# Reordering VectorE and GpSimd work inside the steps of an fp8 attention stage

### What does this kernel compute?

```python
x = x + _L1_xattn_ref(_layernorm(x, axis=-1), ctx_2048, ...)

def _L1_xattn_ref(hidden_states, cond, ...):
    ln_out = _ln(hidden_states, ln_w, ln_b)
    q = _fp8_linear_pertensor(ln_out, wq, wq_scale, q_in_scale).reshape(b, s, g, hpg, d)
    q = _ln(q, qln_w, qln_b)
    k = _fp8_linear_pertensor(ln_out, wk, wk_scale, k_in_scale).reshape(b, s, g, d)
    k = _ln(k, kln_w, kln_b)
    v = _fp8_linear_pertensor(ln_out, wv, wv_scale, v_in_scale).reshape(b, s, g, d)
    core = _gqa(q, k, v).reshape(b, s, nh * d)
    ...
    xout = _gqa(qx, kx, vx).reshape(b, s, nh * d)
    cat = jnp.concatenate([core, xout], axis=-1)
    catq = _div_clamp_fp8(cat, proj_smooth)
    return jnp.einsum('bsi,oi->bso', catq, wproj) * (proj_in_scale * proj_w_scale)
```

### What was edited?

On VectorE the sums of block u - 2 (a reciprocal that the division waits for) move from the head of the step to behind the third rounding pass; the maxima come first, the first rounding pass stands ahead of the scaling of the early heads, and the squares of the late heads come after the output add. On GpSimd the factors of the late heads now come ahead of the division, and those of the early heads ahead of the gathers.

```diff
@@ def dve(self, v): for w in self.steps()
             rounding = self.round_c(v, u - 5) if self.on(u - 5) else iter(())
-            late = [x for x in self.late(w - 1) if self.kind(x) == "N"]
-            if self.on(u - 2):
-                self.sums(v, u - 2)
             if self.on(u - 1):
                 self.maxima(v, u - 1)
+            next(rounding, None)
             for x in self.early(w - 1):
                 self.scale_heads(v, x)
             next(rounding, None)
-            for x in late:
-                self.head_squares(v, x)
             for x in self.made.get(w - 1, []):
                 if x[1] == "o":
                     self.add(v, x)
+            late = [x for x in self.late(w - 1) if self.kind(x) == "N"]
+            for x in late:
+                self.head_squares(v, x)
             next(rounding, None)
-            next(rounding, None)
+            if self.on(u - 2):
+                self.sums(v, u - 2)
             self.prepare(v, w)
             for x in self.early(w):
                 self.head_squares(v, x)
@@ def pool(self, g): for w in self.steps()
             u = w - self.PRE
-            if self.on(u - 2):
-                self.divide(g, u - 2)
             for x in self.late(w - 1):
                 if self.kind(x) == "N":
                     self.head_factors(g, x)
+            if self.on(u - 2):
+                self.divide(g, u - 2)
+            for x in self.early(w):
+                self.head_factors(g, x)
             for j in range(TOP_K):
                 b = self.batch(w, self.GATHERED[j])
                 if b is not None:
                     self.combine.gather(g, self.rows, b, j)
-            for x in self.early(w):
-                self.head_factors(g, x)
```

### Where does the old version spend its time?

One profiled execution on the slowest core, in us unless ns is written; L12 is line 12 of the kernel. 1 busy time (PEld: TensorE's weight loads), 2 busy tenths in 40 slices (PEclk: granted clock), 3 DMA queues, 4 the chain that ended last, 5 costly groups with the idle time before them and its releaser, 6 DMA issues. The chain is left out here.

```text
span 2208.8 us, 41312 instructions
## 1 busy us (share of the span) xinstructions
PE 1898.0 (86%) x12949; PEld 1183.0 (54%) x12949; DVE 1711.3 (77%) x4078; ACT 1376.0 (62%) x3527; POOL 987.7 (45%) x1285
## 2 busy tenths in 40 slices
PE   5999889999859999999999998698488666888878
PEld 3444355666536777777777776465244234333335
DVE  4899849465479999999999987565687676788855
ACT  0677722244148999899988997232266665577753
POOL 4444200344276666566665542432874353334210
PEclk7899959999989999999999999699599778799999
DMA  6577630488340000000100002542797311677610
GB/s 152 136 171 180 150 100 9 150 246 273 118 77 16 22 25 23 18 23 23 22 20 18 4 4 71 180 127 81 210 252 214 108 37 32 146 189 180 158 46 39
DMA packets 258373, 223.66 MB, mean 101 GB/s; under 512 B 36607, under 2 KB 237970, under 8 KB 257906
## 3 DMA queue, kind: packets, MB, share of 16 engines
q1 hardware_dynamic: 234866, 179.26, 30.1%
q0 software_dynamic: 12240, 32.39, 5.7%
q10 hardware_dynamic: 11056, 9.38, 1.3%
HBM read 142.50 MB, written 79.32 MB: 100 GB/s over the span
## 5 line engine op out<-in xcount | busy, mean ns | idle before, releaser
L3612 POOL TENSOR_TENSOR f_hr<-f_hr,half_pow 128x4 f32<-128x4 f32 x192 | 209.4, 1090 | 254.7 <-DVE f_hr L3432 253.4
L966 ACT ACTIVATE a_PT<-bank 128x512 f32<-128x512 f32 x384 | 214.4, 604 | 82.4 <-PE bank L720 74.7
L852 DVE TENSOR_REDUCE a_nm<-bank 128x2 f32<-128x512 f32 x384 | 242.4, 682 | 24.9 <-PE bank L713 22.6
L713 PE MATMUL bank<-a_stack_k,a_stack_q 57*128 57x256 bf16 (+1 forms) x768 | 164.9, 298 | 81.3 <-DVE a_nm L852 45.1
L3305 PE MATMUL bank<-f_cut_w,f_zc 128*128 128x512 f16 x768 | 200.3, 385 | 15.0 <-DVE f_raw L3442 9.1
L3525 ACT ACTIVATE f_Pm<-bank,f_nmax 128x128 f32<-128x128 f32 x512 | 182.6, 384 | 23.1 <-DVE f_nmax L3447 21.8
L966 ACT ACTIVATE f_cut_w<-bank 128x512 f32<-128x512 f32 x256 | 141.7, 600 | 51.5 <-PE bank L720 40.9
L852 DVE TENSOR_REDUCE spare<-bank 128x2 f32<-128x512 f32 x256 | 162.3, 680 | 8.1 <-PE bank L713 6.6
L720 PE MATMUL bank<-a_stack_q,a_stack_k 60*128 60x256 bf16 (+1 forms) x768 | 156.5, 284 | 6.1 <-ACT a_PT L966 5.6
L3537 ACT ACTIVATE f_cb<-bank,f_rsmooth 128x128 bf16<-128x128 f32 x512 | 148.5, 388 | 19.0 <-PE bank L3265 16.7
L3560 ACT ACTIVATE f_sq<-bank 128x512 f32<-128x512 f32 x192 | 117.5, 612 | 62.7 <-PE bank L3305 32.1
(11 more groups left out here) (419 smaller groups left out, 4923.2 us busy)
## 6 DMA issues: line engine op xcount, KB each, us to landing
o<-a_sums SPq DMA_DIRECT2D x32, 512.0 KB
cut<-a_parts SPq DMA_DIRECT2D x64, 192.0 KB
cut<-a_parts SPq DMA_DIRECT2D x96, 128.0 KB
m_w<-in_w SPq DMA_DIRECT2D x32, 368.0 KB
moe_out<-m_oe ACTq DMA_DIRECT2D x32, 256.0 KB
cut<-spare SPq DMA_DIRECT2D x32, 192.0 KB, 3.6
cut<-spare SPq DMA_DIRECT2D x48, 128.0 KB, 2.7
spare<-cut SPq DMA_DIRECT2D x32, 192.0 KB, 3.7
```

Source lines behind the costliest of these rows:

```text
L713: x = t.matmul(ps[:, n * D:(n + 1) * D], self.stack_q[rows, i, slot, n * P:(n + 1) * P], self.stack_k[rows, i, slot, :], start=True, stop= ...
L852: v.tensor_reduce(self.nm[:, g % 2, :, at % self.J, at // self.J], self.k.bank[h % 3][:, :].rearrange("p (n m) -> p n m", n=2), AX.X, ALU. ...
L966: a.activation(self.PT[:, h % 8, :, :].rearrange("p m n -> p (m n)"), self.k.bank[3 + h % 3][:, :], ACT.Exp).then_inc(self.a_exp.sem, 1)
L3612: g.tensor_tensor(f, f, self.k.half_pow[:, 0:self.HPB], ALU.pow).then_inc(self.g_hr.sem, 1)
```

### How long did it take before?

| | |
|---|---|
| time, median of 3 (lowest, highest) | 2210.57 us (2200.76, 2213.55) |
| profiled execution: its time, its span | 2210.57 us, 2208.8 us |
| TensorE matmul busy, whole span | 1898.0 us (86%) |
| VectorE busy | 1711.3 us (77%) |
| ScalarE busy | 1376.0 us (62%) |
| GpSimd busy | 987.7 us (45%) |
| first and last division of the stage (L3606) start at | 657.9 and 1353.8 us |
| granted TensorE clock, 700 to 1300 us | 1.00 of full speed |

### Did it help?

The edit cost 0.81% of the run time.

The changed kernel took 2224.44 us (median of 10 runs, 2216.5 to 2237.68), the kernel before 2208.68 us on the same chip (10 runs, 2198.2 to 2217.44): a ratio of 1.0081 with a 95% interval of 1.0055 to 1.0107. It is slower by 16 us, by the medians.

A forecast was written before the change was run, and what follows sets the result against it. TensorE and VectorE together bound the fp8 attention stage. The first-pass and squares gains less the give-back left about 12 us VectorE relief; TensorE limits, so 8 us was taken: 2210.6 - 8 = 2202.6, range 2185 to 2222 us.

The forecast's parts named there:

- Two engines share the limit: fp8 attention stage: TensorE and VectorE both bound it, each busy 97.5 us of 100; only order changes, not work.
- The ceiling of 16 us: TensorE in the stage: its busy share leaves 2.3% of 696 us, 16 us, as the most it allows.
- The first pass would be freed, about 20 us in 600: VectorE's first rounding pass: later division removes a 0.19 us stall x 107, about 20 us in 600.
- The squares would wait less: VectorE head sums, now after the output add: half of their 9.5 us wait for ScalarE's squares returns.
- 12 to 15 us would be given back: Division beside z's small scalings or clip pair, gathers beside the first pass: stalls return 12 to 15 of 20 us.
- The strongest way to the other side, a late queue of early factors: Early head factors behind the division: 0.2 us wait in 128 steps, stalls fully returned; costs 25 us, 2236; slower 0.16.

### Why was the prediction wrong?

**The main cause.** While GpSimd divides a 128x512 tile in SBUF, VectorE instructions that read two tensors from SBUF, and the one-tensor passes of the rounding and the scaling, are held: they end only after the division. The change moved 128 divisions of 1.03 to 1.3 us away from the maxima, the head scaling and the first rounding pass. They now stand beside the head squares' reduction, which is not held, and beside the fourth rounding pass and the preparation of z (the normalised x of a coming batch), which are: the fourth pass went from 414 to 654 ns and the wide sum of z from 693 to 1411. With the division replaced by a 128x4 power that lasts about as long in the profile (the probabilities left undivided), and the waits of the order kept, both orders took the same: 2190.5 and 2191.8 us, stages 678.7 and 678.0 us. With the real division the stages took 695.9 and 713.1 us.

**Two engines share the limit: right.** VectorE was busy 97.5 and TensorE 97.7 us of 100, and relief ends at TensorE: without the division's access the stage shrank by 17.2 us, and TensorE was then busy 672 of 678.7 us. The ceiling of 16 us that the prediction read from TensorE's busy share in 100 us was a little low; over the whole stage TensorE had 21.2 us idle. Held time is not paid one for one either: in the changed order the real division made VectorE busy 54.7 us longer than the small power did (684.4 and 629.7 us), and the stage 35.1 us longer, since part of it filled time in which VectorE had waited (48.3 us idle with the power, 28.7 with the division).

**The first pass would be freed, about 20 us in 600: right.** Its mean went from 469 to 280 ns, 0.19 us x 107. The third pass gained as well, 358 to 280 ns over the stage, where the timeline had gathers beside it before; they stand beside the second pass now, 280 to 350 ns. Start to start the first and third pass together returned 47.6 us. Not all of that was holding: 28.5 us of it also lie between the two orders with the small division (39.4 to 26.2 and 40.4 to 25.1 us), since the new order lets no pass follow directly on the one whose result it reads (0.32 us from start to start, against 0.20 for a pass that does not), and the gathers have left the third pass; they cost the second one 5.2 us there.

**The squares would wait less: right in the steady part.** VectorE's wait for ScalarE's squares fell from 9.5 to 2.9 us in 700 to 1300 us (half had been expected). Over the whole stage it fell only from 17.5 to 15.0 us.

**12 to 15 us would be given back: this is the step that failed.** The prediction let only the one-tensor passes in the preparation of z be held, the small scalings and the clip pair, in two or three steps of eight, and the first rounding pass by the gathers that end beside it. It put two-tensor instructions at nothing, without a reason. They were the larger part: over the stage, start to start, the fourth pass grew by 26.6 us, the fifth by 5.4, the wide sum of z by 10.0, the last shift of z by 9.1; the small scalings, which had been counted, by 10.7. That is 61.8 us against 12 to 15, and it outweighs the 47.6 us that the first and third pass returned; with 10.4 us more at the reciprocal of the sums and 8.3 less at all other lines the changes add up to 16.3 us, beside the 17.2 us by which the stage grew. The gathers did not reach the first pass (280 ns). The clip pair, which had been counted, was not held at all (391 and 427 ns), because in its steps the division starts only behind the late factors. The trace of the kernel before had no division beside the fourth pass; its 414 ns say only how long it takes alone. It did hold a warning, though. The very first division of the stage stands beside an add of a gathered row, which reads two tensors from SBUF, and that add lasts 1.23 us where the others have a median of 480 ns (start, duration, engine; then minimum, median and maximum over all 96 adds):

```profile
657.89 1.05 POOL L3606 TENSOR_TENSOR f_Pm<-f_Pm,f_rs 128x512 f32<-128x512 f32 x1
...
657.99 1.23 DVE L1141 SCALAR_TENSOR_TENSOR X<-f_rows,wts,X 128x256 f32<-128x256 f32 x1
```

```profile
L1141 DVE SCALAR_TENSOR_TENSOR X<-f_rows,wts,X x96: 473/480/1234, 595.7 to 1213.1; 128x256 f32<-128x256 f32 x96
```

What the prediction could have done is to list each neighbour that the division would get, and to look for the one long instance of such a form before taking it as free.

**The strongest way to the other side, a late queue of early factors: wrong mechanism.** This was the rival at 2236 us, 0.2 us of waiting in each of 128 steps beside stalls that all come back. VectorE's wait for GpSimd's head factors was 1.0 us before and 2.0 us after over the stage, so the 25 us of waiting did not come. Its other half did: the stalls came back, and more. The time moved to that side through holding and not through waiting. A wait of this kind does show when the VectorE half is made alone, 38.8 us; the order of GpSimd in the full change avoids it.

**Why the halves are worse than the whole.** The GpSimd half alone took 2250.3 us and the VectorE half alone 2262.8, against 2224.4 for both. In the first the gather runs ahead of the division and pushes it onto the first pass (630 ns mean) and onto 12 adds of gathered rows (about 1.45 us each); in the second the factors queue behind a division that waits for late sums. Putting only the sums of the changed kernel back to the head of the step took 2265.3 us: one first pass there lasted 1.86 us beside a gather and a division in a row.

**What the move of one pass showed.** With the fourth pass of the changed kernel placed 0.6 us later, behind the scaling of the late heads, its mean fell from 624 to 440 ns and the kernel took 2217.4 us, ratio 1.0043 (1.0014 to 1.0071) to the kernel before. The same instructions, with this pass moved off the division, return about half of the loss, though TensorE also got the scaled late heads earlier (its wait for them fell from 24.8 to 12.9 us), and the run does not separate the two. Whether the rest would go with z's preparation moved as well was not tried.

**Which forms are held.** In the changed kernel the fourth pass, two tensors in SBUF, and the head squares' reduction, one tensor in SBUF, lasted as follows (minimum, median, maximum in ns, whole run):

```profile
L3466 DVE TENSOR_TENSOR f_cs<-f_cb,f_cm x128: 403/425/1203, 677.8 to 1380.8; 128x512 bf16<-128x512 bf16 x128
```

```profile
L3432 DVE TENSOR_REDUCE f_hr<-f_sq x192: 669/681/692, 602.3 to 1340.6; 128x4 f32<-128x516 f32 x192
```

That the reduction and the scaling of heads, which has one tensor in PSUM, run on beside a division is seen in the timeline of the changed kernel with the fourth pass placed later:

```profile
1008.43 1.09 POOL L3606 TENSOR_TENSOR f_Pm<-f_Pm,f_rs 128x512 f32<-128x512 f32 x1
...
1008.53 0.68 DVE L3432 TENSOR_REDUCE f_hr<-f_sq 128x4 f32<-128x516 f32 x1
...
1009.13 0.68 DVE L3442 TENSOR_TENSOR f_raw<-bank,f_hr 128x512 f32<-128x512 f32 x1
...
1009.73 0.42 DVE L3466 TENSOR_TENSOR f_cs<-f_cb,f_cm 128x512 bf16<-128x512 bf16 x1
```

Both begin inside the division (1008.43 to 1009.52) and take 0.68 us each, as everywhere; the fourth pass, now at 1009.73, takes 0.42. The Trainium skill has this split in its page SBUF — State Buffer, section Who interferes with whom: a VectorE instruction with two inputs in SBUF comes into conflict with a GpSimd one that reads SBUF, and on trn2 `tensor_reduce` never does. By that rule, the trace agrees, with 1203 ns against 403 for the fourth pass and 692 at most for the reduction.

### What carries over to other kernels?

Where VectorE and GpSimd both work in SBUF and VectorE is near its limit, an order of instructions is also a choice of what runs beside GpSimd's wide ones: lay the two timelines side by side, put reductions and instructions with a PSUM operand there, and list two-tensor SBUF instructions as well as fast one-tensor passes among those that are held. When one instruction on GpSimd moves, follow where each of its neighbours lands: the 1.1 us gather decided here whether the division met the first pass. A mean that is free of holding in one order is no promise for another.

### What did the hardware show that was not expected?

- Two-tensor instructions of VectorE on SBUF are held as one-tensor passes are: the last shift of z (128x256 f32) 1145 ns beside a division, 485 alone; the wide sum (128x1024 bf16) 1411 and 693; the masking of z, a one-tensor pass (128x1024), 1145 and 427.
- A held instruction ends some way behind the GpSimd one: 0.28 us for the fourth pass that ended at 1008.78, the division at 1008.50.
- GpSimd's busy time in the profile is not the time for which it holds VectorE: with powers of 128x4 elements in place of all divisions, each about 1.0 to 1.27 us in the profile, the fourth pass never took more than 426 ns. The Trainium skill, page SBUF — State Buffer, section Who interferes with whom, says that whoever issues first gets the shared pair of ports for the whole instruction. Beside so small a power the span in the profile does not give that time, and the measured durations decide.
- A gather issue holds one-tensor passes as well, late in its 1.1 us: in the changed kernel 36 second passes that started about 0.7 us into a gather took 518 to 543 ns and ended 0.09 us after it, while one that started 0.47 us into a gather took 278.
- The division's median rose from 1030 to 1100 ns in the changed order. The power in its place rose too, 1008 to 1069, so the rise does not come from the wide access; its cause is open.
